# Expert weight spreads in fours on 32 rows, denominator spreads in pairs on 64 rows

### What is the reference?

```python
x = x + tanh(g_xattn[0]) * xattn0(layernorm(x), ctx, ...)   # 16 heads of 64, full softmax
x = x + tanh(g_ffn[0])   * ffn0(layernorm(x), ...)          # per-unit ReLU network of 64 x 16
x = x + tanh(g_xattn[1]) * xattn1(layernorm(x), ctx, ...)   # 16 heads of 8, keys at strides 1, 2, 4, 8
x = x + tanh(g_ffn[1])   * ffn1(layernorm(x), ...)          # 16 experts, top 2, and a shared part
# xattn0: attn = softmax(clip(q k^T * scale, -11, 11)); out = (attn v) Wo + bo
# ffn1:
logits = x @ gate_w.T
top_w, top_idx = top_k(logits, 2); top_w = softmax(top_w)
dispatch[token, top_idx] += top_w
h = silu(einsum('td,ehd->teh', x, w1))
moe = einsum('teh,te,edh->td', h, dispatch, w2)
```

### Which lines change?

The selection matrix of the expert spreads now lies on all 128 partitions: four spreads have 32 rows each. The dispatch parts are repeated four times before their transpose, so that dT holds a copy in each row group. The eight expert spreads are issued as two batches of four, into banks 2, 5, 7 and 3. The eight denominator spreads use only the 64 rows that hold their pair, and are issued two together. The waits for a batch's banks stand ahead of its first product. The order of bank uses is computed over both halves, and steps in `end_steps` are reordered; `a_c3` comes earlier. In the setup GpSimd builds the wider selection matrix and the scale column.

```diff
-        exp_sel = sb("exp_sel", [32, EB, P], F16)
-        part_scale = sb("part_scale", [32, 1])
+        exp_sel = sb("exp_sel", [P, EB // 4, P], F16)
+        part_scale = sb("part_scale", [P, 1])
...
-        dparts = sb("dparts", [P, GB, 32])
-        dT = sb("dT", [32, TOK], F16)
-
-
-        exp_sel32 = xs[0:32, 2:4].rearrange("p x b d -> p (x b) d")
+        dparts = sb("dparts", [P, GB, 4, 32])
+        dT = sb("dT", [P, TOK], F16)
...
+        BC_BANKS = [2, 5, 7, 3]
...
-            use(("bc", i), [7, 5][i % 2])
+            if i == 4:
+                use("c3T", 3)
+            use(("bc", i), BC_BANKS[i % 4])
...
+        places = {}
+        used = list(setup_uses)
+        for turn in range(G + 1):
+            for name, k in (uses if turn < G else tail_uses):
+                t = turn if of_a(name) else turn - 1
+                if t >= 0:
+                    places[(name, t)] = (k, used[k])
+                    used[k] += 1
...
         def end_steps():
             yield from [("b_merge",), ("a_spread", 0), ("a_spread", 1), ("a_spread", 2), ("a_spread", 3), ("b_merge_turn",)]
-            yield from [("a_wo", 0), ("a_spread", 4), ("a_wo", 1), ("a_spread", 5), ("b_out1",), ("b_ln4_stats",), ("a_wo", 2)]
-            yield from [("a_spread", 6), ("b_ln4",), ("a_wo", 3), ("a_spread", 7), ("a_wo", 4), ("a_wo", 5), ("b_turn4",), ("a_wo", 6), ("a_wo", 7)]
+            yield from [("a_wo", 0), ("a_wo", 1), ("a_spread", 4), ("a_spread", 5), ("b_out1",), ("b_ln4_stats",), ("a_wo", 2)]
+            yield from [("a_wo", 3), ("a_spread", 6), ("a_spread", 7), ("b_ln4",), ("a_wo", 4), ("a_wo", 5), ("b_turn4",), ("a_wo", 6), ("a_wo", 7)]
             yield ("b_gate",)
             for i, name in enumerate(up4_order):
                 if i == 2:
                     yield ("b_gate_turn",)
                 yield ("b_dT",) if name == "dT" else ("b_up4", name[1])
-            yield from [("a_x1",), ("b_bc", 0), ("b_bc", 1), ("n_turn",), ("a_late", 1), ("a_late", 2)]
+            yield ("a_x1",)
+            for i in range(4):
+                yield ("b_bc", i)
+            yield from [("n_turn",), ("a_late", 1), ("a_late", 2)]
             yield from [("b_down4", EB + j) for j in range(SB)]
             for i in range(EB):
                 yield ("b_down4", i)
-                if i + 2 < EB:
-                    yield ("b_bc", i + 2)
+                if i == 1:
+                    yield from [("a_c3",), ("a_gather",)]
+                if i == 2:
+                    yield from [("b_bc", 4 + j) for j in range(4)]
                 if i == 0:
                     yield ("a_ln2",)
                 if i == 2:
-                    yield from [("a_turn2",), ("a_c3",), ("a_gather",)]
+                    yield ("a_turn2",)
                 if i == 3:
                     yield from [("a_s2",), *[("a_up2", j) for j in range(UNITS)]]
             yield from [("n_split",), ("a_late", 3), ("b_out",)]
...
-                dve.tensor_copy(dparts[:, :, 0:E], disp_h[:])
-                dve.tensor_tensor(dparts[:, :, E:2 * E], disp[:], disp_h[:], ALU.subtract).then_inc(sems["dparts_ready"], 1)
+                hi, both = (v[:].unsqueeze(2).broadcast_to([P, GB, 4, E]) for v in (disp_h, disp))
+                dve.tensor_copy(dparts[:, :, :, 0:E], hi)
+                dve.tensor_tensor(dparts[:, :, :, E:2 * E], both, hi, ALU.subtract).then_inc(sems["dparts_ready"], 1)
...
-                act.activation(dT[:], bank("dT")[0:32], ACT.Copy, scale=part_scale[:, 0:1]).then_inc(moved_of("dT"), 1)
+                act.activation(dT[:], bank("dT"), ACT.Copy, scale=part_scale[:, 0:1]).then_inc(moved_of("dT"), 1)
...
-                wait_free(pe, ("spread", i), t)
-                pe.matmul(bank(("spread", i)), pair_sel[:, i, :], rden_all[:].rearrange("p b n -> p (b n)"), start=True, stop=True)\
+                if i % 2 == 0:
+                    wait_free(pe, ("spread", i), t)
+                    wait_free(pe, ("spread", i + 1), t)
+                r = slice(64 * (i % 2), 64 * (i % 2) + 64)
+                pe.matmul(bank(("spread", i)), pair_sel[r, i, :], rden_all[r].rearrange("p b n -> p (b n)"), start=True, stop=True)\
...
-                    last = turn(bank("dT")[0:32, b * N:(b + 1) * N], dparts[:, b, :])
+                    last = turn(bank("dT")[:, b * N:(b + 1) * N], dparts[:, b].rearrange("p r e -> p (r e)"))
                 last.then_inc(full_of("dT"), 1)
 
             def b_bc(t, i):
                 if i == 0:
                     wait_moved(pe, "dT", t)
-                wait_free(pe, ("bc", i), t)
-                pe.matmul(bank(("bc", i)), exp_sel[:, i, :], dT[:], start=True, stop=True).then_inc(full_of(("bc", i)), 1)
+                if i % 4 == 0:
+                    for j in range(4):
+                        wait_free(pe, ("bc", i + j), t)
+                r = slice(32 * (i % 4), 32 * (i % 4) + 32)
+                pe.matmul(bank(("bc", i)), exp_sel[r, i // 4, :], dT[r, :], start=True, stop=True).then_inc(full_of(("bc", i)), 1)
 
             def b_down4(t, i):
```

More of the change, by code:

```diff
@@ L163, in gated_layers @@
         disp, disp_h = sb("disp", [P, GB, E]), sb("disp_h", [P, GB, E], F16)
-        dparts = sb("dparts", [P, GB, 32])
-        dT = sb("dT", [32, TOK], F16)
-        exp_sel32 = xs[0:32, 2:4].rearrange("p x b d -> p (x b) d")
+        dparts = sb("dparts", [P, GB, 4, 32])
+        dT = sb("dT", [P, TOK], F16)
+        exp_sel32 = xs[:, 2, 0:EB // 4]
+        row_block = xs[:, 3, 0, 0:4]
         kT_flat = kT[:, :, :].rearrange("p a n -> p (a n)")
@@ L180, in gated_layers, with use, tail_use, of_a @@
         ps = es.enter_context(nc.psum_tensor("ps", [P, 8, 512], F32))
-        uses = {}
-        count = [0] * 8
+        uses, tail_uses = [], []
         setup_uses = [0, 0, 0, 0, 0, 3, 2, 2]
-        def use(name, bank, uses=uses, count=count):
-            uses[name] = (bank, count[bank])
-            count[bank] += 1
+        def use(name, bank):
+            uses.append((name, bank))
+        def tail_use(name, bank):
+            tail_uses.append((name, bank))
+        def of_a(name):
+            return (name if isinstance(name, str) else name[0]) in ("a_xT", "a_cT", "q", "v", "k", "s", "av", "den", "spread", "wo", "c3T", "s2") or name == ("xT", 0)
         up4_order = [("up4", i) for i in [*range(EB - 2), *range(EB, EB + 2 * SB)]] + ["dT"] + [("up4", i) for i in range(EB - 2, EB)]
+        BC_BANKS = [2, 5, 7, 3]
         STEP_B_BANKS = [("g2", 7), ("down2", 6), ("k1", 5), (("v1", 0), 7), (("v1", 1), 6), (("v1", 2), 5), (("v1", 3), 7),
@@ L217, in gated_layers @@
         use("wo", 4)
-        use("c3T", 3)
         use(("xT", 0), 4)
@@ L256, in gated_layers @@
         for i in range(EB):
-            tail_use(("bc", i), [7, 5][i % 2])
+            tail_use(("bc", i), BC_BANKS[i % 4])
         tail_use("down4", 6)
@@ L264, in in_tail, with bank @@
             return t == G - 1
-        def place(name, t):
[L268 to L272, removed]
+        places = {}
[6 more added lines that the diff above has]
+                    used[k] += 1
+        def place(name, t):
+            return places[(name, t)]
         def bank_of(name, t):
-            return (tail_uses if in_tail(t) and name in tail_uses else uses)[name][0]
-        def bank(name, t=0):
+            return places[(name, t)][0]
+        def bank(name, t=1):
             return ps[:, bank_of(name, t), :]
@@ L302, in wait_all_moved @@
             for name in names:
-                table = tail_uses if in_tail(t) and name in tail_uses else uses
-                k, n = table[name]
-                if k not in last or n > table[last[k]][1]:
+                k, n = place(name, t)
+                if k not in last or n > place(last[k], t)[1]:
                     last[k] = name
@@ L316, in p1_of, with full_of, moved_of @@
             return p1_more if in_tail(t) and b % 2 else p1
-        def full_of(name, t=0):
+        def full_of(name, t=1):
             return full[bank_of(name, t)]
-        def moved_of(name, t=0):
+        def moved_of(name, t=1):
             return moved[bank_of(name, t)]
@@ L552, in a_setup @@
                 pool.memset(exp_sel32[:], 0.0)
-                pool.memset(part_scale[:], 1.0)
+                pool.memset(row_block, 1.0)
                 step(pool.memset(disp[:], 0.0))
@@ L588, in a_setup @@
                     select(m4, [[0, 2], [k, 2], [0, DH1]], first + k - 1, -1, ALU.is_ge, 0.0)
[L590 to L593, removed]
+                e4 = exp_sel32[:].rearrange("p g (s n) -> p g s n", s=2)
+                for r in range(4):
+                    select(e4, [[-8, EB // 4], [-1, 2], [0, 64]], -34 * r, 1, ALU.not_equal, 1.0)
+                    select(e4, [[-8, EB // 4], [-1, 2], [0, 64]], -34 * r - E, 1, ALU.not_equal, 1.0 / LO)
+                select(row_block, [[-32, 4]], -E, 1, ALU.is_ge, 0.0)
+                select(row_block, [[32, 4]], 31, -1, ALU.is_ge, 0.0)
+                for n in (2, 1):
```

(2 more changed lines are left out.)

### What does the profiler show before the change?

One profiled execution on the slowest core, in us unless ns is written; L12 is line 12 of the kernel. 1 busy time (PEld: TensorE's weight loads), 2 busy tenths in 40 slices (PEclk: granted clock), 3 DMA queues, 4 the chain that ended last, 5 costly groups with the idle time before them and its releaser, 6 DMA issues. The chain is left out here.

```text
span 462.4 us, 8867 instructions
## 1 busy us (share of the span) xinstructions
PE 403.8 (87%) x3523; PEld 310.2 (67%) x3523; DVE 280.7 (61%) x883; ACT 218.3 (47%) x372; POOL 84.9 (18%) x165
## 2 busy tenths in 40 slices
PE   0789997997999999998999999998999998476596
PEld 0568775486787878576888777676778775244375
DVE  4646564275688667355879665556778563692443
ACT  2537615636456276253564367256642545243140
POOL 4882003240100123040100123040001040400100
PEclk9999998898999999998999999999999999987599
DMA  6711000200000000200000001000000000000000
GB/s 183 211 29 47 1 1 8 60 0 2 1 3 1 1 1 23 67 1 1 4 1 1 0 2 45 0 1 1 1 3 1 1 0 25 0 0 1 0 2 23
DMA packets 16704, 8.75 MB, mean 19 GB/s; under 512 B 4744, under 2 KB 16408, under 8 KB 16536
## 3 DMA queue, kind: packets, MB, share of 16 engines
q1 hardware_dynamic: 16664, 8.19, 6.4%
HBM read 7.14 MB, written 1.05 MB: 18 GB/s over the span
## 5 line engine op out<-in xcount | busy, mean ns | idle before, releaser
L622 POOL TENSOR_TENSOR b_rs<-b_mv,eps 128x4 f32<-128x4 f32 x12 | 2.4, 201 | 246.8 <-DVE b_mv L801 246.8
L762 DVE TENSOR_SCALAR probs<-probs 120x512 f32<-120x512 f32 x64 | 26.2, 425 | 27.6 <-ACT probs L1041 25.5
L1459 PE MATMUL ps<-down_w,hid 128*128 128x128 f32 x320 | 42.4, 281 | 0.3 <-ACT hid L1124 0.3
L1459 PEld LDWEIGHTS ps<-down_w,hid 128*128 128x128 f32 x320 | 38.1, 191 | 5.6 <-issue 4.1
L1047 ACT COPY qT<-ps 128x512 f32<-128x512 f32 x32 | 18.7, 586 | 42.1 <-PE ps L1263 42.1
L865 DVE TENSOR_REDUCE mx<-ps 128x4 f32<-128x480 f32 (+1 forms) x64 | 20.6, 386 | 27.8 <-PE ps L1368 27.7
L1041 ACT ACTIVATE probs<-ps 120x512 f32<-120x512 f32 x64 | 32.8, 597 | 1.9 <-PE ps L1234 1.9
L966 DVE TENSOR_TENSOR hid<-ps,hid 128x512 f32<-128x512 f32 x32 | 21.6, 685 | 19.8 <-PE ps L1451 19.8
L1284 PE MATMUL ps<-wo_s,qT 128*128 128x128 f32 x256 | 32.7, 276 | 0.2 <-DVE qT L781 0.2
L1284 PEld LDWEIGHTS ps<-wo_s,qT 128*128 128x128 f32 x256 | 31.4, 192 | 1.7 <-DVE qT L781 1.2
L1263 PEld LDWEIGHTS ps<-probs,v 120*64 120x64 f32 x512 | 27.9, 137 | 6.7 <-issue 6.7
(11 more groups left out here) (244 smaller groups left out, 936.7 us busy)
## 6 DMA issues: line engine op xcount, KB each, us to landing
c_in<-in_ctx_dram SPq DMA_DIRECT2D x8, 240.0 KB, 3.4
x_in<-in_x_dram SPq DMA_DIRECT2D x4, 256.0 KB, 3.0
kT<-in_L_xattn_Wkv_dram SPq DMA_DIRECT2D x1, 1024.0 KB, 8.3
hid<-in_L_ffn_w_dram SPq DMA_DIRECT2D x2, 512.0 KB, 5.7
out_dram<-xs SPq DMA_DIRECT2D x4, 256.0 KB, 2.4
kT<-in_L_xattn_Wq_dram SPq DMA_DIRECT2D x1, 512.0 KB, 6.2
wo_s<-in_L_xattn_Wo_dram SPq DMA_DIRECT2D x1, 512.0 KB, 7.6
hid<-in_L_ffn_sfc_dram SPq DMA_DIRECT2D x3, 128.0 KB, 4.6
```

Of the source, the lines that this page charges most:

```text
L762: dve.tensor_scalar(probs[:, c], probs[:, c], EXP_LOW, EXP_HIGH, ALU.max, ALU.min).then_inc(sems["p_ready"], 1)
L1459: last = pe.matmul(bank("down4")[:, b * D:(b + 1) * D], hid[:, i, b * N:(b + 1) * N], down_w[:, i, :], start=(i == EB and b == 0), stop=(i ...
```

### How fast was the old version?

| what | value |
|---|---|
| time, median of 3 runs | 462.71 us (461.39 to 463.15) |
| profiled execution, own time | 464.16 us |
| span of the profile | 462.4 us |
| granted TensorE clock, mean | 0.963 of full |
| TensorE busy | 403.8 us (87%) |
| VectorE busy | 280.7 us (61%) |
| ScalarE busy | 218.3 us (47%) |
| GpSimd busy | 84.9 us (18%) |

### What was expected?

TensorE, 87% busy, was taken to bound most of the span, with the change acting at its buffer hand-offs with VectorE. 462.7 - 1.65 - 1.0 + 3 x 0.3 gave about 461.0 us, 8 times in 10 between 456.5 and 464.5 us.

### Faster or slower?

Change in run time: +1.9%.

The changed kernel takes 470.98 us (median of 4 runs, 470.19 to 473.24), the kernel before 462.4 us beside it: ratio 1.0191, 95% interval 1.0158 to 1.0225. It is slower by 8.6 us in the medians. Medians and ranges here take in every execution, while the ratios leave out the slow ones, over 1.5% above the fastest of the same kernel. The profiled execution took 470.24 us at a span of 468.5 us, 6.1 us over the 462.4 us span before.

A forecast was written before the change was run, and what follows sets the result against it.

The forecast's parts named there:

- The products overlap: On TensorE, four expert spreads on disjoint 32-row groups into four banks take about 0.4 us, if they overlap.
- The wait for xt_lo: Ahead of the win product in three of four groups: a new wait of about 2 us, behind expert products on VectorE.
- Three turns at +0.3 us each: In three of four groups, the new wait outweighs the 1.65 us saved on expert spreads: net +0.3 us each.
- The end keeps its 1.65 us: The last group has no such win product to wait for, so it keeps its 1.65 us saving.
- The denominator spreads gain nothing beside a partner: About 1.2 us of TensorE saved per group becomes waiting, except in the first group, with no second half beside it.
- the new waiting at b_nrm: At the turn, which already waited 0.65 us for b_nrm: its VectorE and GpSimd chain gets no shorter, so savings become waiting.
- The start, the first group's half a: The first group, with no second half beside it, keeps some 1 us of the denominator spreads' saving.
- a sum at an unchanged clock: Whole kernel: 462.7 - 1.65 - 1.0 + 3 x 0.3 = about 461.0 us, with no term for the clock.
- The rival named in the forecast: Win product wait over 3 us in each of three groups, b_nrm 0.3 us later: about 465.5 us; no separate chance given.

### Why was the prediction wrong?

The forecast was 461.0 us, between 456.5 and 464.5 us; the kernel took 470.98 us against 462.4 us. The changed order cost the time in two ways. It put the second batch of four expert products on VectorE ahead of xt_lo, for which TensorE waits, and this wait, 9.3 us in all against 0.7 us, ate the saving. And TensorE ran longer at half clock, above all in the last stretch, the half b of the last group, which has no partner. With only the turn and split for the win product moved ahead of that batch, the kernel took 459.85 us, 11.1 us less. With the changed order and the spreads themselves as before, not on separate row groups, it took 471.77 us. Why the clock is lower stays open.

The profiled executions had spans of 462.4 us before and 468.5 us after, and the 6.1 us between them are these. The start gave -0.5 us, the three turns of the pipeline that hold two halves +0.1, +0.3 and +3.7 us, the last stretch up to its `b_dT` +5.0 us, and the rest up to the end -2.5 us.

- **The products overlap: right.** The forecast was 0.4 us for four expert spreads. They took 0.33 us, where one took 0.31 us before and four issued together on the same rows took 0.96 us. The Trainium skill, TensorEngine Tiling (Array Packing), Tiling Modes, lists four row tiles of 32 rows each; the trace agrees, with that 0.33 us.
- **The wait for xt_lo: right in place, a little small, and missed once.** Forecast was about 2 us in three groups. It was 2.5 us in each of these, and the first group's wait rose as well, from 0.7 to 1.8 us, as the split of c3 now stands ahead of xt_lo there too. In all the wait rose from 0.7 to 9.3 us.
- **Three turns at +0.3 us each: right in two, in part by luck.** They came out at +0.1, +0.3 and +3.7 us. The clock was 0.97 and 0.98 in the first two, before and after alike; in the third it fell from 1.00 to 0.97. In the first two TensorE's busy time fell by 2.9 and 2.6 us, more than the 1.65 us of the forecast, and the waits were longer than forecast too.
- **The end keeps its 1.65 us: right in sign, but not by overlap alone.** From `b_dT` of the last group to the end the span fell from 18.4 to 15.9 us, by 2.5 us. With the changed order and the spreads not on separate row groups it was 17.0 us, so 1.4 us go with the order and batches and 1.1 us with the overlap.
- **The denominator spreads gain nothing beside a partner: right in amount.** With these spreads alone changed, the two executions at a high clock took 462.1 and 462.3 us, as the kernel before. The forecast looked for the new waiting at b_nrm; that wait fell from 10.8 to 10.2 us in the changed kernel, and the wait for the merge product of half b rose from 0.9 to 2.1 us. The start, the first group's half a, gave 0.5 us, not 1.0.
- **The failed step: a sum at an unchanged clock.** It took every stretch at the clock of the trace before, and the last stretch as untouched. Up to `b_dT` that stretch has the same steps, yet it took 64.0 us at a mean clock of 0.73 against 59.0 us at 0.83: +5.0 us, the largest single term, with 4.9 us more of TensorE's busy time. The third turn's 3.7 us came with a lower clock too: 0.97 over 103.2 us is 6 us at half clock, which I estimate at up to 3 us. The other terms sum to -0.5 + 0.1 + 0.3 - 2.5 = -2.6 us. The rival named in the forecast, a wait over 3 us and a later b_nrm at 465.5 us, did not occur; the wait stayed at 2.5 us.

What the clock goes with, one program shows by itself. With the turn moved, the kernel took 455.3 us at a mean clock of 0.966 and 460.4 us at 0.952. With the expert spreads alone changed it took 463.3 to 464.5 us at 0.955 to 0.963 and 467.5 to 472.2 us at 0.938 to 0.944. So at a high clock the wait eats the saving, about as was forecast. The Trainium skill, TensorE: Matmul & The Clock Gate, Terms, puts the penalty at about the throttled time times (1 - K/N), half of it at half clock. The last stretch had 15 us more at half clock (35 against 20), which by that rule is 7.5 us as an estimate; the stretch became 5.0 us longer. The same page of the Trainium skill says, in What's actually happening, that one kernel has a different number of slow matmuls at its start from run to run. What differs here from run to run is the mean clock of the whole execution, 0.948 to 0.966 in ten executions of one kernel, and no run here shows where in it. Nor does this mean give the whole difference: the kernel before took 463.6 us in an execution at 0.959 and 467.7 us in one at 0.956. That is 3 us more at half clock, worth at most about 1.5 us by my estimate, where 4.1 us were measured.

What brings the lower clock is not settled. It does not need products on separate row groups: with the changed order and the spreads as before the clock was 0.941 in each of four executions. Nor does it need the 2.5 us waits at the end of the turns: with the turn moved, six of ten executions were at 0.948 to 0.952. The kernel before had it in three of 42 executions, at 0.956. Four unused reductions in its first group, some 300 us ahead of the last stretch, brought 0.938 to 0.952 in four of seven. Two or five such reductions in the changed kernel left it at 0.935 to 0.942 in all eight executions.

### What carries over to other kernels?

Batching products on row groups also batches their consumers: look in the order of the consuming engine for what stands behind the batch, and move ahead of it what TensorE needs next (here xt_lo, one step, 11.1 us). Where a dependent stretch runs at a mean clock of 0.83, the trace of the kernel before is one draw of that clock and not a constant: carry some 5 us on the slow side of the range when anything ahead of the stretch moves. Repeat a variant often enough to see both clocks before two are compared, and compare executions of like clock. Even then the mean clock does not give the time to better than some 3 us, as the kernel before shows with 463.6 us at 0.959 and 467.7 us at 0.956.

### What did the runs show of the hardware that was not expected?

- Further waits of 9.1 us for xt_lo, made with unused VectorE work in the kernel before and nothing else, cost 16.4 us in the median. Its profiled execution was 3.8 us longer in the third turn, its wait included, and 6.8 us in a last stretch whose program was the same (65.8 us at 0.69, against 59.0 us at 0.83).
- With a wait 2.4 us longer in the first group alone, the mean clock of an execution was 0.952 or less in four of seven. The kernel before kept 0.959 or more in all 16 executions beside it, and in 39 of 42 over all sessions; shifted, it ranged from 0.971 to 0.938, and from 464.3 to 472.9 us. Where in the program the clock was lower is not shown.
- Four products of 32 rows and 512 columns on separate row groups held TensorE for 0.33 us, and four on the same rows for 0.96 us.
- In the changed kernel's end the spells at half clock fell where TensorE alternated between short work and waits for VectorE and ScalarE: 388.60 to 452.60 us, busy 43.19 of 64.00 us, clock 0.73. The dense stretch that followed, busy 12.13 of 13.20 us, had 1.00.
